# A copy of transposed probabilities ahead of a query part, a reordered prologue, and output-layer halves between late transposes

### What is the reference?

```python
h = einsum('bct,bcd->bdt', x, weights[condition])          # mix tokens, 16 weight sets
q, k, v = h @ Wq.T, h @ Wk.T, h @ Wv.T                     # 32 query heads, 8 key/value heads of 16
q, k = rope(q), rope(k)
attn = softmax(q @ k.T / sqrt(16) + causal_mask)
x = x + (attn @ v) @ Wo.T
base, logits = x @ W.T, x @ Wr.T + language_bias           # 8 experts of rank 16
gates = softmax over the top 2 of logits
z = base + 2.0 * einsum('bter,bte,eor->bto', x @ A, gates, B)
x = x + z @ Wf.T + bias + sum_e coeffs[e] * scales[e] * (z @ A_e.T) @ B_e.T
```

### Which lines change?

On ScalarE the copy of the last transposed probabilities (`probs_T_copy(k, 3)`) goes ahead of the high part of the second query half (`q_high(n, 2)`) in bodies 1 to 6. In the prologue, operations on all engines take new places: low parts of the expert weights (`w2b2_low`), of the output weight (`wo_low`) and of the router, the language biases, the rope of pair 1, projections of pair 1 and the fourth fused product. The output weight's load moves from SyncE's queue to ScalarE's. The load of the FFN updates is cut in two, each with its own semaphore, and the update products run with their first halves ahead of the second; two blank matmuls go. Output layers are cut in two parts of two chunks each, which can stand apart: in body 6 and after the loop, parts stand between transposes and between output projections.

```diff
-BLANK_PRODUCTS = 11
+BLANK_PRODUCTS = 9
@@ SyncE
-            sp.wait_ge(sm["w2b2_l"], 2)
-            sp.wait_ge(sm["w2b2_l_dve"], 2)
-            sp.dma_start(wo_raw, wo).then_inc(sm["wo_in"], 16)
@@ GpSimd, body 0
-                    rope_sum(n, 0)
-                    k_low(n)
+                    rope_sum(n, 1)
                     k_blocks_low(n, 0, 0)
-                    rope_sum(n, 1)
+                    k_blocks_low(n, 0, 1)
                     shift(k, 2)
-                    k_blocks_low(n, 0, 1)
+                    q_low(n, 1)
                     shift(k, 3)
                     normalise(k, 2)
-                    q_low(n, 1)
+                    rope_sum(n, 2)
                     normalise(k, 3)
-                    rope_sum(n, 2)
                     q_low(n, 2)
...
+                if k == 0:
+                    router_low()
@@ GpSimd, prologue
             rope_sum(0, 1)
+            k_blocks_low(0, 0, 1)
             q_low(0, 1)
-            k_blocks_low(0, 0, 1)
             rope_sum(0, 2)
             q_low(0, 2)
-            router_low()
+            wo_low(0)
+            wo_low(1)
             shift(0, 0)
             k_blocks_low(0, 1, 0)
-            k_blocks_low(0, 1, 1)
             shift(0, 1)
             normalise(0, 0)
+            k_blocks_low(0, 1, 1)
+            rope_sum(1, 0)
             normalise(0, 1)
-            wo_low(0)
-            wo_low(1)
+            k_low(1)
@@ ScalarE
-            act.dma_start(afbf_sb[:, :, :], afbf).then_inc(sm["update_in"], 16)
+            act.dma_start(afbf_sb[:, 0:2, :], afbf[:, 0:2, :]).then_inc(update_in[0], 16)
+            act.dma_start(afbf_sb[:, 2:4, :], afbf[:, 2:4, :]).then_inc(update_in[1], 16)
...
+            def load_wo():
+                act.wait_ge(sm["w2b2_l"], 2)
+                act.wait_ge(sm["w2b2_l_dve"], 2)
+                act.dma_start(wo_raw, wo).then_inc(sm["wo_in"], 16)
@@ ScalarE, body
+                if k == 0:
+                    fused_high(3)
...
                 if k == 0:
-                    k_high(n)
                     o_high(k, 0)
...
                 else:
+                    probs_T_copy(k, 3)
                     q_high(n, 2)
-                    probs_T_copy(k, 3)
@@ ScalarE, prologue
             k_blocks_high(0, 0)
+            k_blocks_high(0, 1)
             q_high(0, 1)
             value_copy(0)
             mix_high(1, 0)
-            k_blocks_high(0, 1)
+            load_wo()
             fused_high(0)
             q_high(0, 2)
+            wo_high()
+            fused_high(1)
             mix_high(1, 1)
-            fused_high(1)
-            router_high()
             exps(0, 0)
             fused_high(2)
+            value_high(1)
             exps(0, 1)
-            wo_high()
-            fused_high(3)
-            value_high(1)
+            k_high(1)
+            router_high()
@@ VectorE, body 0
                 if k == 0:
-                    rope(n, 1)
+                    add_identity(3)
+                    fused_low(3)
+                    place_numbers()
                 add_mask(k, 2)
...
+                else:
+                    language_biases()
@@ VectorE, prologue
             w2b2_low(2)
+            w2b2_low(3)
             rope(0, 2)
-            w2b2_low(3)
+            add_identity(0)
             mix_low(1, 0)
-            add_identity(0)
             fused_low(0)
-            mix_low(1, 1)
             add_identity(1)
+            wo_low(2)
             add_mask(0, 0)
             row_max(0, 0)
+            wo_low(3)
             fused_low(1)
+            mix_low(1, 1)
             add_identity(2)
+            add_mask(0, 1)
+            row_max(0, 1)
             row_sums(0, 0)
             row_inverses(0, 0)
-            add_mask(0, 1)
-            row_max(0, 1)
             fused_low(2)
-            language_biases()
-            add_identity(3)
+            rope(1, 0)
             row_sums(0, 1)
             row_inverses(0, 1)
-            wo_low(2)
-            fused_low(3)
-            rope(1, 0)
-            place_numbers()
-            wo_low(3)
+            rope(1, 1)
@@ VectorE, after the loop
-            o_low(q, 0)
             row_sums(q, 3)
             row_inverses(q, 3)
+            o_low(q, 0)
...
+            gh_low(p, 1)
             add_residual(q, 0)
-            gh_low(p, 1)
             add_residual(q, 1)
+            finish(p, 1)
             x1_low_last(q)
-            finish(p, 1)
@@ TensorE, body
                 if k == 0:
-                    project_q(n, 1)
+                    fused_product(3)
...
+                if k == PAIRS - 2:
+                    output_part(p, 0, 1, 0)
                 probs_T(k, 3)
-                if k > 0 and pair(n + 1):
+                if k == PAIRS - 2:
+                    output_part(p, 0, 1, 1)
+                elif k > 0:
                     mix(n + 1, 0)
-                elif k > 0:
-                    output_layers(p, 0, 1)
@@ TensorE, prologue
-            update_product(0)
+            for m in range(C):
+                update_product(m, 0)
             mix(0, 0)
-            update_product(1)
-            update_product(2)
+            update_product(0, 1)
+            update_product(1, 1)
             mix(0, 1)
-            update_product(3)
+            update_product(2, 1)
+            update_product(3, 1)
...
             fused_product(0)
+            fused_product(1)
             mix(1, 1)
-            fused_product(1)
             scores(0, 0)
             fused_product(2)
             scores(0, 1)
-            fused_product(3)
             project_kv(1)
+            project_q(1, 1)
@@ TensorE, after the loop
             probs_T(q, 0)
+            output_part(p - 1, 1, 1, 0)
             probs_T(q, 1)
-            output_layers(p - 1, 1, 1)
+            output_part(p - 1, 1, 1, 1)
...
-            output_layers(p, 1, 0)
+            output_part(p, 1, 0, 0)
             probs_T(q, 2)
+            output_part(p, 1, 0, 1)
             probs_T(q, 3)
+            output_part(p, 1, 1, 0)
             transpose_gated(p, 0)
             values(q, 2)
             values(q, 3)
             add_experts(p, 0)
-            for c in range(C):
-                output_projection(q, c)
+            output_part(p, 1, 1, 1)
+            output_projection(q, 0)
+            output_projection(q, 1)
             transpose_gated(p, 1)
-            output_layers(p, 1, 1)
+            output_projection(q, 2)
+            output_projection(q, 3)
             add_experts(p, 1)
-            output_layers(q, 0, 0)
-            output_layers(q, 1, 0)
+            output_part(q, 0, 0, 0)
+            output_part(q, 1, 0, 0)
+            output_part(q, 0, 0, 1)
+            output_part(q, 1, 0, 1)
```

More of the change, by code:

```diff
@@ L80, in program @@
         afbf_sb = sb("afbf_sb", [P, 4, D])
-        af_sb, bf_sb = afbf_sb[:, 0:2], afbf_sb[:, 2:4]
+        af_sb = [afbf_sb[:, 2 * e] for e in range(2)]
+        bf_sb = [afbf_sb[:, 2 * e + 1] for e in range(2)]
         cw = sb("cw", [P, 3, 2])
@@ L175, in gated_columns @@
             return output_banks(p, t)[0][:, HALF:HALF + P]
-        names = """const_in cond_in cw_in update_in wf_in w2_in wo_in a2r_in bias_in zeroed wqkv_h wqkv_l wo_h wo_l
+        names = """const_in cond_in cw_in wf_in w2_in wo_in a2r_in bias_in zeroed wqkv_h wqkv_l wo_h wo_l
             scaled wprod wfull_sum wfull_h wfull_l w2b2_h w2b2_l w2b2_l_dve fused_sum fused_h fused_l a2r_h a2r_l
@@ L184, in program @@
         wqkv_in = [sem(f"wqkv_in{c}") for c in range(C)]
+        update_in = [sem(f"update_in{e}") for e in range(2)]
         x_in = [sem(f"x_in{t}") for t in range(2)]
@@ L668, in _ @@
             gate_exp(p, 1)
+            gh_high(p, 1)
             x1_high(q, 0)
-            gh_high(p, 1)
             x1_high(q, 1)
@@ L761, in language_biases @@
                 nc.vector.tensor_copy(idsf[:, :], ids[:, :]).then_inc(sm["biased"], 1)
-                dve.wait_ge(sm["biased"], 1)
+                dve.wait_ge(sm["biased"], 2)
                 nc.vector.tensor_tensor(lbias[:, :, :], idsf[:, :].unsqueeze(2).broadcast_to([P, TILES, E2]),
@@ L765, in language_biases @@
                                         ALU.is_equal).then_inc(sm["biased"], 1)
-                dve.wait_ge(sm["biased"], 2)
+                dve.wait_ge(sm["biased"], 3)
                 nc.vector.tensor_scalar(lbias[:, :, :], lbias[:, :, :], LANG_BIAS, None,
                                         ALU.mult).then_inc(sm["biased"], 1)
-                dve.wait_ge(sm["biased"], 3)
+                dve.wait_ge(sm["biased"], 4)
             def place_numbers():
@@ L773, in place_numbers @@
                 nc.vector.tensor_copy(numbers, iota).then_inc(sm["biased"], 1)
-                dve.wait_ge(sm["biased"], 4)
             def choose_experts(p, t):
@@ L851, in scale_updates @@
                 dve.wait_ge(sm["scaled"], 1)
-                dve.wait_ge(sm["update_in"], 16)
                 for e in range(2):
```

(40 more changed lines are left out.)

### Where does the old version spend its time?

How to read it: one execution, slowest core, us unless ns; L and a number is a source line. 1 busy time by engine, 2 the same in 40 slices (tenths; PEclk the granted TensorE clock), 3 DMA queues, 4 the chain that set the end, 5 groups by cost and what they waited for, 6 DMA issues and landing times.

```text
span 306.9 us, 6371 instructions
## 1 busy us (share of the span) xinstructions
PE 289.8 (94%) x2274; PEld 272.8 (89%) x2274; DVE 207.0 (67%) x489; ACT 132.3 (43%) x287; POOL 181.7 (59%) x174
## 2 busy tenths in 40 slices
PE   6996997969999999999999999999999998998995
PEld 6595886959998999899989999999989997987895
DVE  1598478946785768675867587757857685748453
ACT  1566325644274246423662436342642464234220
POOL 4058287947785837664794568475857477564100
PEclk9999799999999999999999999999999999999999
DMA  6960270011302140123202320215011301203101
GB/s 247 401 237 18 34 263 3 3 28 43 106 1 33 39 151 28 26 45 107 74 17 53 103 74 4 39 41 163 4 31 41 105 1 22 49 2 103 36 34 68
DMA packets 33793, 22.06 MB, mean 72 GB/s; under 512 B 21602, under 2 KB 27874, under 8 KB 33506
## 3 DMA queue, kind: packets, MB, share of 16 engines
q1 hardware_dynamic: 31954, 16.11, 18.8%
q10 hardware_dynamic: 1680, 5.53, 4.6%
q0 software_dynamic: 128, 0.02, 0.0%
HBM read 16.40 MB, written 5.24 MB: 71 GB/s over the span
## 4 chain that ended last, share of the span: by engine, by line
PE 56%; POOL 21%; DVE 12%; issue 4%; ACT 4%; DMA 2%; DVEq 0%; ACTq 0%; POOLq 0%
PE b_qkv L1023 23%; PE b_out L1023 10%; PE b_s L1023 8%; POOL q_sum L323 6%; DVE rope_sin L706 4%; PE b_po L1128 4%; POOL wqkv_raw L313 4%; POOL QT_lo L303 3%; POOL Kbd_lo L342 3%; PE b_mix L1036 2%; PE b_out L1189 2%; POOL wqkv_raw L308 2%; DVE rope_cos L703 2%; DMA afbf_sb<-afbf_dram 2%; PE b_out L1187 2%
## 5 line engine op out<-in xcount | busy, mean ns | idle before, releaser
L308 POOL TENSOR_TENSOR wqkv_raw<-wqkv_raw,rowmax 128x512 f32<-128x512 f32 x32 | 33.6, 1050 | 64.2 <-DVE rowmax L718 64.0
L1023 PE MATMUL b_qkv<-hT_hi,wqkv_hi 128*128 128x256 f32 x192 | 54.1, 282 | 0.0
L1023 PE MATMUL b_qkv<-hT_hi,wqkv_lo 128*128 128x256 f32 x192 | 53.9, 281 | 0.0
L1023 PE MATMUL b_qkv<-hT_lo,wqkv_hi 128*128 128x256 f32 x192 | 53.9, 281 | 0.0
L514 ACT ACTIVATE wqkv_raw<-wqkv_raw 128x512 f32<-128x512 f32 x32 | 20.1, 629 | 62.2 <-POOL wqkv_raw L308 62.1
L313 POOL TENSOR_TENSOR wqkv_raw<-wqkv_raw,rowinv 128x512 f32<-128x512 f32 x32 | 34.0, 1061 | 6.9 <-DVE rowinv L726 6.9
L1023 PEld LDWEIGHTS b_qkv<-hT_hi,wqkv_hi 128*128 128x128 f32 x192 | 36.2, 189 | 0.5 <-DVE hT_lo L680 0.5
L1023 PEld LDWEIGHTS b_qkv<-hT_lo,wqkv_hi 128*128 128x128 f32 x192 | 36.2, 189 | 0.0
L1023 PEld LDWEIGHTS b_qkv<-hT_hi,wqkv_lo 128*128 128x128 f32 x192 | 36.2, 188 | 0.0
L342 POOL TENSOR_TENSOR Kbd_lo<-kT_lo,const 128x512 fp32r<-128x512 f32 x32 | 33.0, 1042 | 0.2
L712 DVE TENSOR_TENSOR wqkv_raw<-b_s,const 128x512 f32<-128x512 f32 x32 | 22.1, 689 | 14.1 <-PE b_s L1023 13.8
(11 more groups left out here) (190 smaller groups left out, 773.0 us busy)
## 6 DMA issues: line engine op xcount, KB each, us to landing
xt<-x_dram SPq DMA_DIRECT2D x16, 256.0 KB, 3.6
wfull<-xT_dram SPq DMA_DIRECT2D x8, 512.0 KB, 3.5
out_dram<-afbf_sb SPq DMA_DIRECT2D x16, 256.0 KB, 2.1
wqkv_raw<-wqkv_dram ACTq DMA_DIRECT2D x4, 384.0 KB, 6.3
w2b_raw<-w2b_dram ACTq DMA_DIRECT2D x2, 640.0 KB, 9.8
afbf_sb<-afbf_dram ACTq DMA_DIRECT2D x1, 1024.0 KB, 5.4
wfull<-wf_dram ACTq DMA_DIRECT2D x1, 1024.0 KB, 7.4
v_scratch<-vst SPq DMA_DIRECT2D x16, 64.0 KB
```

Source lines behind the costliest of these rows:

```text
L308: nc.gpsimd.tensor_tensor(att[:, u % 2], att[:, u % 2], m, ALU.subtract).then_inc(sm["shifted"], 1)
L1023: last = nc.tensor.matmul(dst, a, b, start=(first and c == 0 and n == 0), stop=(final and c == len(chunks) - 1 and n == 2))
```

### How long did it take before?

| what | value |
|---|---|
| time, median of 3 runs | 308.88 us (308.81 to 308.89) |
| profiled execution: time, span | 309.0 us, 306.9 us |
| TensorE (PE) busy | 289.8 us, 94% |
| VectorE (DVE) busy | 207.0 us, 67% |
| GpSimd (POOL) busy | 181.7 us, 59% |
| ScalarE (ACT) busy | 132.3 us, 43% |
| granted TensorE clock, mean | 0.994 |
| granted clock in the slice 30.7 to 38.4 us | 0.7 in tenths |
| load of packed expert weights, 640 KB each, to landing | 9.8 us |
| FFN updates, one load of 1024 KB, to landing | 5.4 us |

### What was expected?

The prediction took TensorE, busy for 94% of the span, to bound the kernel. Prologue 4.8, bodies 1.2 and end 1.0 us summed to 7.0 us saved: 301.9 us, between 299.3 and 304.9, with a chance of 0.89 for faster.

### Faster or slower?

Faster: a run takes 1.3% less time than it did.

The changed kernel takes 304.01 us (median of 4 runs, 303.80 to 304.94) against 308.85 us before (4 runs beside them). The ratio is 0.9873, with a 95% interval of 0.9840 to 0.9905: it is faster by 4.8 us by the medians, where 7.0 us were forecast. That is a saving of 1.3%; with a threshold of 2%, which is where the forecast's chances put "faster", it comes under "the same", to which the forecast gave 0.05. The profiled execution took 304.19 us.

A forecast was written before the change was run, and what follows sets the result against it.

The forecast's parts named there:

- The prologue: Stretch before the bodies: new places for operations and loads were to save 4.8 us in all.
- wait for the expert weights' low part gone: Prologue: fused products no longer wait for VectorE's last low part, made ahead of the third rope; 2.4 us credited.
- clock no longer falls behind that wait: Prologue: six 512-column matmuls and the mix ahead of them run at full clock; an estimated 1.6 us credited.
- wait for normalised probabilities shorter: Prologue: GpSimd's output-weight low parts leave the stretch between normalising and the next rope sum; 1.5 of 1.9 us credited.
- halved load of the updates, fewer blank products: Prologue's start: half an update load and two blank products fewer let first products start some 0.8 us earlier.
- wait for the output weight's load: Prologue: ScalarE stands still for this load before copying the mixed tokens; 1.5 us lost.
- The bodies: Six bodies: the swap ends 2.7 us of waits for copied probabilities; 0.2 us each stays, 1.2 us in all.
- The end: End: output halves fill waits for normalised probabilities, part of 3.9 us in five places; 1.0 us credited.
- The rival: Prologue: output weight lands as slowly as 640 KB loads (9.8 us), first softmax 2 us later, about 310.0 us; slower 0.06.

### Why was the prediction wrong: the saving was put too high?

**Main cause of what was measured.** The change saves 4.8 us by the medians, in three places that add up in the profiled executions: 2.0 us in the prologue, 0.85 in the bodies, 1.9 at the end. The biggest gain of the new order itself is the filling of TensorE's waits at the end. With the end's new order alone the kernel took 307.19 us (ratio 0.9946, 0.9924 to 0.9967), and the stretch from the last pair's first scores to the last expert matmuls shrank from 42.71 to 40.76 us: output halves now stand where TensorE had waited 0.8 us for normalised probabilities, 0.5 for the last attention outputs and 0.3 for gated experts. Of the prologue's 2.0 us, about 1.6 is a low TensorE clock that the profiled run of the kernel before had and that of the changed one had not. At full clock alone the saving is 3.5 us (304.01 us in four runs, 307.52 in 15 runs of the kernel before, made later).

**The prologue was forecast at 4.8 us and gave 2.0. This is the step that failed:** a term taken for a gain cost time, and a wait was put at nothing. The terms, as the profiled executions have them (the start is priced by the first fused product, which begins at 26.25 us in place of 25.84):

| term of the prologue | forecast | measured |
|---|---|---|
| wait for the expert weights' low part gone | 2.4 | 2.4 |
| clock no longer falls behind that wait | 1.6 | 1.56 |
| wait for normalised probabilities shorter | 1.5 | 1.1 |
| halved load of the updates, fewer blank products | 0.8 | -0.4 |
| wait for the output weight's load | -1.5 | -1.4 |
| first scores wait for the query low part | nothing | -1.0 |
| later waits up to the scores of pair 1 | nothing | -0.3 |
| sum | 4.8 | 2.0 |

Two terms carry most of the miss. The first is the start, credited with 0.8 us because half a load and two blank products fewer stood ahead of the first update products. The trace shows the opposite: a load of 512 KB took 6.3 us to landing where the whole 1024 KB had taken 5.4, so those products began at 7.94 us in place of 7.41. The first query weights, next on the same queue, were converted at 9.8 us in place of 7.75, and the loads that ScalarE issues behind that conversion slid with them. The Trainium skill ("DMA: Bandwidth & Descriptors", "Queues, rings and completion order") says that each DMA engine consumes a ring's descriptors in their order; the trace agrees, with VectorE starting on the whole load at 6.78 us and the query weights ready at 7.75, and starting on the second half at 8.55 us and the weights ready at 9.8. That order does not explain why the halves land later: the bytes ahead of the weights are the same 1024 KB. In the first 7.67 us the DMA engines were as busy as before (share 0.68) but moved 188 GB/s in place of 247, and 128 fewer packets are of 8 KB or more (159 for 287); whether the smaller packets are the reason, no run separates. With only the start changed, the trace had these same delays, but the time cannot be told from the kernel before (ratio 1.0021, 0.9999 to 1.0044); with only the start put back, the changed kernel took 303.69 us in place of 304.01, within the spread of its runs. The second is the wait of 1.0 us at the first scores. The forecast took TensorE's 2.4 us as free and did not ask when GpSimd would have the query low part: TensorE now reaches the scores at 32.9 us, and the low part ends at 33.6. These two make 2.2 of the 2.8 us; the rest is the shorter gain at the normalised probabilities (1.1 for 1.5) and 0.3 us of later waits.

**The low clock is no fixed cost.** The forecast was right that the clock falls behind the 2.4 us wait (0.76 from 31 to 38 us; matmuls of 512 columns started 0.43 us apart in place of 0.23, the lower of TensorE's two levels, 1.2 and 2.4 GHz) and right in the price: the same matmuls took 6.02 us with the fall and 4.46 us in an execution that had the wait but no fall, 1.56 us less. But it took the fall as certain. Of 35 runs of the kernel before, 20 show a mean clock of 0.994 and a median of 309.12 us, 15 show 1.00 and 307.52. The four runs of the changed kernel all show 1.00. Four runs are few, and with the output weight's conversion moved back as well, four of eight show 0.994 again, so that the fall is gone for good is not shown. Of the prologue's 2.0 us in the profiled executions, though, most is this fall, gone; without it, the prologue's new order is worth about 0.4 us net by the profiled executions. That order was not run alone, so this figure is what is left over, not a measurement. The Trainium skill ("TensorE: Matmul & The Clock Gate", Part 1) says of the slow matmuls at a kernel's start that their number varies from run to run of one kernel. The 35 runs show the like of a fall in mid-kernel. One line of the prologue, the fourth low part ahead of the rope, taken alone, was worth 1.0 us at full clock (306.50 against 307.52): the wait of 2.42 us went, and 1.43 us of it came back at the next mix of tokens. The changed kernel avoids that one by standing a second fused product ahead of the mix.

**The bodies: mechanism right, 1.2 us forecast, 0.85 found.** Copying the probabilities ahead of the query part removed all six waits of the values, 2.7 us, and the scores right behind them then waited 0.2 to 0.3 us for GpSimd's query low part. With this swap alone the kernel took 306.85 us at full clock, 0.7 us under the kernel before. The forecast of 0.2 us a body, read from the 0.42 us between the end of the low part and the scores, was close: where these scores wait for GpSimd, they start 0.26 us after its low part ends (157.31 + 1.28 = 158.59, scores at 158.85), so only the rest was to be had.

**The end: 1.0 us forecast, 1.9 found.** Only waits for normalised probabilities had been counted. The 0.5 us for the attention outputs and the 0.3 us for the gated experts went too. This shortfall of 0.9 us hid a third of the prologue's miss, which is luck: without it the time would have stood at the upper end of the range of 299.3 to 304.9 us and not inside it, at 304.01. The chance of 0.89 for faster did not fit that range, whose part above 302.7 us is itself a saving under 2%.

**The rival did not come.** The forecast's way to end slower was an output weight that lands late, with about 310.0 us. It landed at 33.99 us, 5.9 us after its issue, and ScalarE had stood still for 1.72 us. The wait of 1.4 us behind it was sized right. With the conversion of that weight put behind the first softmax, one execution took 302.08 us, but the median of eight was 303.70; four of those runs show the lower mean clock, and why the rest are not all as fast stays open.

### What carries over to other kernels?

Before crediting the end of a wait, look for the next operand of the work behind it: twice here (query low part, mixed tokens) 1.0 and 1.4 us of a 2.4 us wait came back at the next producer. Cutting a load in two made each half land later than the whole had, and all that the queue issues behind it up to 2 us late, so price what stands behind a load, not only what it feeds. Waits near the end of a kernel, with independent matmuls to hand, were the surest gain here.

### What did the runs show of the hardware?

The clock fell behind a wait of 2.42 us in one execution and stayed full behind one of 2.64 us in another; in a third it fell behind 1.89 us (granted 0.63 for the 4.6 us after it). The one fall that could be priced cost 1.56 us, and the kernel before has medians of 307.5 us at a mean clock of 1.00 and 309.1 at 0.994. A change of under 0.5% here can only be judged at one clock, and even there with care: two of the 15 runs at 1.00 took 309.7 us, for a reason that no profile shows.
